# A six-stage decoder on one core: a turned down product in the experts, with edits to attention, mixing and routing

### Which function is being tuned?

```python
# L0_attn: 16 heads of 8
zn = layernorm(z) * ln_w + ln_b
q, k, v = split(zn @ W_qkv + b_qkv)
z = z + softmax(q k^T / sqrt(8)) v @ W_proj + b_proj
# L0_xattn
part1 = einsum('bld,ed->ble', x1, W1)
part2 = einsum('bld,ed->be', x2, W2) / x2.shape[1]
return part1 + part2[:, None, :] + b
# L0_ffn
scores = softmax(x @ gate_w.T)
topk_w, topk_i = top_k(scores, 2)
topk_w = topk_w / (topk_w.sum(-1) + 1e-20) * 2.5
g = silu(einsum('td,edf->etf', x, w_gate)) * einsum('td,edf->etf', x, w_up)
y = einsum('te,etd->td', combine, einsum('etf,efd->etd', g, w_down))
return y + swiglu(x, sw_gate, sw_up, sw_down)
# whole
x = layernorm(x + L0_attn(x)); x = layernorm(x + L0_xattn(x, ctx)); x = layernorm(x + L0_ffn(x))
# then L1_attn (a gated recurrence and an MLP), L1_xattn and L1_ffn, not touched
```

### What was edited?

Four edits come together. In attention, TensorE issues the first half's eight transposes of the probabilities before the three input products of a later sequence, not after them. In mixing, the product is computed transposed, one float32 matmul of 512 columns with `wxT` as weights; the context's means become a bias that ScalarE adds on the way out of PSUM, and four transposes turn the result back; the copies of `x_tok`, the broadcast means and the bias sum go, and the low parts of two weights move to GpSimd. In routing, two passes of maximum, mark and remove replace the comparison of all pairs, and the 32 transposes read `parts` directly. In the experts, ScalarE and GpSimd split each hidden chunk into two float32r parts; the down product becomes three float32r matmuls of 512 columns into `yT_ps`, three chunks behind; a group's result is copied, turned back by four transposes, and normalised later in the next group.

```diff
@@ -411,8 +411,6 @@
             def body(t, p):
                 i2, b2, i3, b3, i4, b4 = t - 2, t % 2, t - 3, (t - 3) % 2, t - 4, t % 2
-                if live(i4, NB):
-                    turn(i4, b4, 0)
                 if live(i3, NB):
                     scores(i3, b3, 1)
                 if live(i4, NB):
@@ -441,6 +439,8 @@
                                 last = nc.tensor.matmul(out[32 * j:32 * j + 32, cols], lhsT, probT[:, b, h, :],
                                                         start=(g == 0), stop=(g == 3))
                     last.then_inc(pv_ps, 1)
+                if live(i3, NB):
+                    turn(i3, b3, 0)
...
+            pool.wait_ge(part_s, 2)
+            nc.gpsimd.tensor_tensor(K.wup[1][:, 0:FF], K.wu[:], K.wup[0][:, 0:FF].bitcast(F32), ALU.subtract)
+            pool.wait_ge(part_s, 3)
+            nc.gpsimd.tensor_tensor(K.wdp[1][:], K.wd[:], K.wdp[0][:].bitcast(F32), ALU.subtract)
+
+            def body(t, p):
                 i, b = t - 2, p
                 if live(i, NG):
                     wait(pool, agg, i * 4 + 4)
...
-            for n, (w, parts) in enumerate(((K.wg, K.wgp), (K.wu, K.wup))):
-                dve.wait_ge(part_s, n + 1)
-                nc.vector.tensor_tensor(parts[1][:, 0:FF], w[:], parts[0][:, 0:FF].bitcast(F32), ALU.subtract)
...
-            dve.wait_ge(mean_s, 1)
-
-            def body(t, p):
-                i, b = t, p
-                if live(i, NG):
-                    wait(dve, xT_ps, i - 1)
-                    nc.vector.tensor_copy(xs[:, b], K.X[:, bass.ds(i * 4, 4), :]).then_inc(xs_s, 1)
+            dve.wait_ge(part_s, 1)
+            nc.vector.tensor_tensor(K.wgp[1][:, 0:FF], K.wg[:], K.wgp[0][:, 0:FF].bitcast(F32), ALU.subtract)
+
+            def body(t, p):
+                i, b = t - 3, (p - 3) % 2
+                if live(i, NG):
+                    wait(dve, rst, i + 1)
+                    for n in range(4):
+                        nc.vector.tensor_scalar(K.X[:, i * 4 + n, :], r[:, b, n], mv[:, b, n, 0:1],
+                                                rstd[:, b, n:n + 1], ALU.subtract, ALU.mult).then_inc(x_s, 1)
                 i, b = t - 2, p
...
+                    wait(dve, y_p, i + 1)
                     nc.vector.tensor_tensor(r[:, b], y_ps[:].rearrange("s (n d) -> s n d", n=4),
-                                            xb[:, b], ALU.add).then_inc(r_s, 1)
+                                            K.X[:, bass.ds(i * 4, 4), :], ALU.add).then_inc(r_s, 1)
...
-                i, b = t, p
-                if live(i, NG):
-                    wait(dve, y_s, i - 1)
-                    nc.vector.tensor_copy(mT[:, b].rearrange("d (n s) -> d n s", n=4),
-                                          mean_row[:, bass.ds(i * 4, 4)].unsqueeze(2).to_broadcast([D, 4, S])
-                                          ).then_inc(mT_s, 1)
-                i, b = t - 2, p
-                if live(i, NG):
-                    wait(dve, rst, i + 1)
-                    wait(dve, x2T_ps, i - 1)
-                    for n in range(4):
-                        nc.vector.tensor_scalar(x2s[:, b, n], r[:, b, n], mv[:, b, n, 0:1],
-                                                rstd[:, b, n:n + 1], ALU.subtract, ALU.mult).then_inc(x_s, 1)
-                if live(i, NG):
-                    wait(dve, x_s, i * 4 + 4)
-                    nc.vector.tensor_copy(K.X[:, bass.ds(i * 4, 4), :], x2s[:, b]).then_inc(X_s, 1)
...
-                if live(i, NG):
-                    wait(dve, lg_ps, i + 1)
-                    nc.vector.tensor_copy(K.logits[:, bass.ds(i * 4, 4), :],
-                                          logit_ps[:, 0:32].rearrange("s (n e) -> s n e", n=4)).then_inc(lg_s, 1)
...
+            nc.scalar.copy(K.wdp[0][:], K.wd[:]).then_inc(part_s, 1)
+
+            def body(t, p):
+                i, b = t - 1, (p - 1) % 2
+                if live(i, NG):
+                    if i == 0:
+                        wait(act, bias_s, 1)
+                    wait(act, yT_p, i + 1)
+                    wait(act, y_p, i - 1)
+                    for n in range(4):
+                        last = nc.scalar.activation(yT[:, b, n], yT_ps[:, S * n:S * n + S], ACT.Identity,
+                                                    bias=bias[:, i * 4 + n:i * 4 + n + 1])
+                    last.then_inc(yT_s, 1)
+                i, b = t, p
+                if live(i, NG):
+                    wait(act, xT_p, i + 1)
+                    wait(act, yT_p, i - 1)
+                    nc.scalar.copy(xT[:, b], turn_ps[:]).then_inc(xT_s, 1)
...
+                    wait(act, lg_p, i + 1)
+                    nc.scalar.copy(K.logits[:, bass.ds(i * 4, 4), :],
+                                   logit_ps[:, 0:32].rearrange("s (n e) -> s n e", n=4)).then_inc(lg_s, 1)
...
-            for n in range(NB):
-                last = nc.tensor.matmul(mean_ps[:, n:n + 1], K.CTX[:, n, :], inv[:, 0:1], start=True, stop=True)
-            last.then_inc(mean_p, 1)
-            pe.wait_ge(prep_s, 2)
...
-            def body(t, p):
+            def body(t, p):
+                i, b = t - 1, (p - 1) % 2
+                if live(i, NG):
+                    wait(pe, xT_s, i + 1)
+                    wait(pe, yT_s, i)
+                    nc.tensor.matmul(yT_ps[:], K.wxT[:, 0:128], xT[:, b], start=True, stop=True).then_inc(yT_p, 1)
+                i = t
+                if live(i, NG):
+                    wait(pe, xT_s, i)
+                    for n in range(4):
+                        last = nc.tensor.transpose(turn_ps[:, 128 * n:128 * n + 128], K.X[:, i * 4 + n, :], K.ident[:])
+                    last.then_inc(xT_p, 1)
+                if t == 0:
+                    context_means()
...
-                    wait(pe, xT_s, i + 1)
-                    wait(pe, mT_s, i + 1)
+                    wait(pe, yT_s, i + 1)
                     wait(pe, r_s, i)
                     for n in range(4):
-                        c = slice(128 * n, 128 * n + 128)
-                        nc.tensor.matmul(y_ps[:, c], xT[:, b, c], K.wxT[:, 0:128], start=True, stop=False)
-                        last = nc.tensor.matmul(y_ps[:, c], mT[:, b, c], K.wxT[:, 128:256], start=False, stop=True)
-                    last.then_inc(y_s, 1)
-                i = t
-                if live(i, NG):
-                    wait(pe, xs_s, i + 1)
-                    wait(pe, xT_s, i)
-                    for n in range(4):
-                        last = nc.tensor.transpose(turn_ps[:, 128 * n:128 * n + 128], xs[:, p, n], K.ident[:])
-                    last.then_inc(xT_ps, 1)
+                        last = nc.tensor.transpose(y_ps[:, 128 * n:128 * n + 128], yT[:, b, n], K.ident[:])
+                    last.then_inc(y_p, 1)
...
+            def context_means():
+
+                pe.wait_ge(K.wx_in, K.n_in[K.wx_in.name])
+                for n in range(2):
+                    nc.tensor.transpose(prep[:, 128 * n:128 * n + 128], K.wx[:, 128 * n:128 * n + 128], K.ident[:])
+                nc.tensor.transpose(prep[:, 256:264], K.gate_raw[:], K.ident[0:8, 0:8]).then_inc(prep_p, 1)
+                pe.wait_ge(K.ctx_in, K.n_in[K.ctx_in.name])
+                pe.wait_ge(pick_s, 1)
+                for n in range(NB):
+                    last = nc.tensor.matmul(mean_ps[0:NB, 0:D], pick[:, NB - 1 - n:2 * NB - 1 - n], K.CTX[:, n, :],
+                                            start=(n == 0), stop=(n == NB - 1))
+                last.then_inc(mean_p, 1)
+                pe.wait_ge(means_s, 1)
+                nc.tensor.transpose(mean_ps[:, 128:128 + NB], means[:], K.ident[0:NB, 0:NB]).then_inc(meanT_p, 1)
+                pe.wait_ge(prep_s, 1)
+                pe.wait_ge(meanT_s, 1)
+                nc.tensor.matmul(mean_ps[:, 256:256 + NB], K.wxT[:, 128:256], meanT[:], start=True, stop=True
+                                 ).then_inc(bias_p, 1)
...
-            then(nc.vector.tensor_tensor(e[:], prob[:], over(sum2[:]), ALU.mult))
-            for b in range(0, NB, 8):
-                j_ = e[:, b:b + 8].unsqueeze(2).to_broadcast([S, 8, NE, NE])
-                e_ = e[:, b:b + 8].unsqueeze(3).to_broadcast([S, 8, NE, NE])
-                nc.vector.tensor_tensor(gt[:, b:b + 8], j_, e_, ALU.is_gt)
-                then(nc.vector.tensor_tensor(eq[:, b:b + 8], j_, e_, ALU.is_equal))
-            then(nc.vector.tensor_tensor(eq[:].rearrange("s b e j -> s b (e j)"),
-                                         eq[:].rearrange("s b e j -> s b (e j)"),
-                                         K.tie[:].unsqueeze(1).to_broadcast([S, NB, NE * NE]), ALU.mult))
-            then(nc.vector.tensor_tensor(gt[:], gt[:], eq[:], ALU.add))
-            then(nc.vector.tensor_reduce(rank[:], gt[:], AX, ALU.add))
-            then(nc.vector.scalar_tensor_tensor(out=comb[:], in0=rank[:], scalar=1.5, in1=e[:],
-                                                op0=ALU.is_lt, op1=ALU.mult))
```

(200 more changed lines are left out.)

65 lines of the change are left out of this document (23 added, 42 removed).

### What does the profiler show before the change?

The page is one execution under the profiler, slowest core; times in us unless marked ns, Lnnn a source line. Parts: engine busy times, 40 slices in busy tenths (PEclk is TensorE's granted clock), DMA queues, the critical chain, the costliest instruction groups (busy, mean ns, idle before and its releaser), DMA issues. The chain is left out here.

```text
span 1891.0 us, 36528 instructions
## 1 busy us (share of the span) xinstructions
PE 1639.8 (87%) x12363; PEld 1171.1 (62%) x12393; DVE 1414.1 (75%) x3499; ACT 1059.2 (56%) x2760; POOL 886.6 (47%) x1241
## 2 busy tenths in 40 slices
PE   5888887579999976775999999999999999998565
PEld 3666667557777755662566666666666666666332
DVE  4777765755555558984998889888988898887586
ACT  3777771122222213333777777777777777775486
POOL 2444444200000013457766667666766666661287
PEclk9999996679999988996999999999999999999755
DMA  7200000000000000000000000000000000000000
GB/s 195 65 2 2 2 1 1 1 1 1 1 1 1 1 1 1 1 1 0 1 1 2 1 1 2 1 1 1 2 1 2 2 1 1 2 1 1 2 22 23
DMA packets 25898, 16.57 MB, mean 9 GB/s; under 512 B 4489, under 2 KB 25073, under 8 KB 25586
## 3 DMA queue, kind: packets, MB, share of 16 engines
q1 hardware_dynamic: 25714, 14.23, 2.8%
HBM read 12.13 MB, written 2.10 MB: 8 GB/s over the span
## 5 line engine op out<-in xcount | busy, mean ns | idle before, releaser
L1220 POOL TENSOR_TENSOR e_rs<-e_ssm,minus_half 128x8 f32<-128x8 f32 x192 | 339.8, 1770 | 16.0
L1387 ACT ACTIVATE e_prob<-psum,e_neg_max 128x256 f32<-128x256 f32 x512 | 235.9, 473 | 193.3 <-DVE e_neg_max L1272 131.6
L1272 DVE TENSOR_REDUCE e_neg_max<-psum 128x2 f32<-128x512 f32 x256 | 162.8, 677 | 75.8 <-PE psum L1465 75.8
L840 ACT ACTIVATE c_gate<-psum 128x512 f32<-128x512 f32 x112 | 67.0, 598 | 229.6 <-PE psum L850 229.6
L1218 POOL TENSOR_SCALAR e_ssm<-e_ss 128x8 f32<-128x8 f32 x192 | 58.4, 304 | 253.4 <-DVE e_ss L1292 253.3
L1506 PEld LDWEIGHTS psum<-ident,e_qk 128*128 128x128 f32 x768 | 93.7, 141 | 127.6 <-issue 121.0
L1482 PE MATMUL psum<-ident,e_prob 128*128 128x128 f32 x1024 | 161.9, 281 | 7.9 <-DVE e_probT L1278 7.7
L789 POOL TENSOR_TENSOR c_veps<-c_mv,eps 128x4 f32<-128x4 f32 x8 | 1.6, 202 | 326.4 <-DVE c_mv L823 326.4
L1286 DVE TENSOR_SCALAR e_prob<-e_prob,e_rden 128x256 f32<-128x256 f32 x512 | 146.9, 351 | 4.5
L371 ACT ACTIVATE a_prob<-psum,a_neg_max 128x128 f32<-128x128 f32 x512 | 142.1, 430 | 12.4 <-DVE a_neg_max L307 12.4
L1465 PE MATMUL psum<-e_kT,e_qT 64*128 64x256 f32 x1024 | 146.1, 404 | 0.0
(11 more groups left out here) (259 smaller groups left out, 3993.0 us busy)
## 6 DMA issues: line engine op xcount, KB each, us to landing
ctx_tok<-in_ctx SPq DMA_DIRECT2D x4, 512.0 KB, 8.3
out_dram<-f_xo SPq DMA_DIRECT2D x32, 64.0 KB, 1.5
x_tok<-in_x SPq DMA_DIRECT2D x4, 448.0 KB, 6.7
wkv<-in_L_xattn_Wkv SPq DMA_DIRECT2D x1, 1024.0 KB, 6.1
expert_of<-in_c_expert_of SPq DMA_DIRECT2D x1, 704.0 KB, 6.5
wg<-in_L_ffn_w_gate SPq DMA_DIRECT2D x1, 704.0 KB, 5.6
wu<-in_L_ffn_w_up SPq DMA_DIRECT2D x1, 704.0 KB, 6.8
wd<-in_L_ffn_w_down SPq DMA_DIRECT2D x1, 704.0 KB, 5.9
```

Source lines behind the costliest of these rows:

```text
L1220: nc.gpsimd.tensor_tensor(rs[:, c], ssm[:, c], K.half[:, 0:8], ALU.pow).then_inc(rs_s, 1)
L1272: nc.vector.tensor_reduce(neg_max[:, b4, h0:h0 + 3:2], score[odd][:].rearrange("q (h k) -> q h k", h=2), AX, ALU.max, negate=True).then_in ...
L1387: last = nc.scalar.activation(prob[:, b4, h], score[odd][:, 256 * n:256 * n + 256], ACT.Exp, bias=neg_max[:, b4, h:h + 1], accum_out=den[: ...
```

### What were the times without the change?

| what | value |
|---|---|
| time, median of 3 (range) | 1889.94 us (1889.88 to 1891.68) |
| profiled execution: own time, span | 1892.81 us, 1891.0 us |
| busy PE, DVE, ACT, POOL | 87%, 75%, 56%, 47% |
| self attention, about | 0 to 284 us, one step 8.02 us |
| context mixing, about | 284 to 368 us, one step 6.84 us |
| routing, about | 368 to 394 us |
| experts, about | 394 to 704 us |
| PE busy in 40 to 160 us (attention) | 107.6 of 120 us |
| PE busy in 430 to 505 us (experts) | 70.6 of 75 us |
| ScalarE idle before the copies of L378, all 64 | 59.3 us, ended by TensorE's L408 |

### What happened to the run time?

Faster: a run takes 3.7% less time than it did.

The changed kernel takes 1820.56 us (median of 4, 1820.17 to 1821.98) against 1890.81 us (1889.88 to 1892.14): ratio 0.9625, 95% interval 0.961 to 0.9639, 70.3 us less. The prediction was 1830 us, 60 us less.

What follows compares the result with a forecast made beforehand. Each touched stage sets its own time: attention bound by a loop, mixing by TensorE and VectorE alternating, routing by VectorE, experts by TensorE. Savings 21 + 18 + 9 + 12 = 60 us give 1830 us, range 1806 to 1858 us.

Steps and rivals of the forecast that it cites:

- The experts' term: Experts stage: TensorE is bound; cheaper down product and less waiting, minus turning back and a longer tail, save 12 us net.
- the group's wait: Experts: TensorE's wait for VectorE's sum at each group, 14.1 us in all, mostly goes.
- the cheaper product: Experts: three float32r matmuls cost 0.88 us against 1.07 us a down chunk; only 0.05 us of each counted, 6 us.
- turning back and a longer tail: Experts: turning the result back and a longer tail cost 7 us.
- The attention term: Attention: input products leave the loop, TensorE becomes the limit; 0.7 us over some 30 steps, 21 us saved.
- Mixing: Mixing stage: half the product and three VectorE copies a group go; step from 6.84 to about 5.2 us, 18 us saved.
- Routing: Routing stage: serial on VectorE; long passes go, about eleven of 256 elements come; 9 us saved.
- The strongest way to end slower: Experts: GpSimd's subtraction and VectorE's multiplications delay each other, 62 us more, about 1904 us; chance of any slower result 0.05.

### Why the sum was nearly right and its terms were not

**The main cause of the 70 us is the experts stage, 38.2 us shorter (305.8 to 267.6 us), from two things of about the same size.** First, TensorE no longer waits at each group's start for VectorE to read the last group's sum. Given a second PSUM bank, and nothing else, the kernel before took 1872.85 us instead of 1893.12 (its median in that series), and its experts 284.1 us: 21.7 us. Second, the down product of three float32r matmuls is shorter than float32: with the product turned and deferred as in the change, but in float32, the kernel took 1836.21 us and its experts 285.7 us, 18.1 more than the change. Between 284.1 and 285.7 us lies the turning, 1.6 us net, which is within what this stage moves with unchanged code (267.6 to 270.4 us in three runs). So -21.7 + 1.6 - 18.1 = -38.2 us.

**That the sum came out near is luck.** The experts gave 26 us more than forecast, mixing 4.7 more, attention 17.5 less; the errors cancelled in part.

**The experts' term, forecast at 12 us, had the right mechanism and two sizes too small.** The prediction priced the group's wait at its idle time, 14.1 us. Behind four of the seven waits of 2.0 us the products then ran at a lower granted clock (0.89 in the 15 us around one, 1.00 before and behind). A group took 34.6 us without the wait, 36.8 us with it, and 38.4 us where the clock fell too; removing the waits gave 21.7 us.

The other size is the cheaper product: the prediction counted 0.05 us a chunk, 6 us in all, since busy times overlap. The distance between equal instructions of neighbouring chunks, which it did not read, is 2.52 us with float32 products of 128 columns and 2.31 with float32r parts; over all chunks that makes some 24 us, an estimate. Most of it is the float32r form: against one turned float32 product (2.49 us) it saves 0.18 us a chunk, 112 x 0.18 = 20 us, of which the stage as a whole shows 18.1.

The third size, 7 us for turning back and a longer tail, was about right: between -21.7 - 24 and the measured -38.2 us lie 7 to 8 us. The Trainium skill's page "FP8 and Floating Point Precision", section "TensorE Precision Notes", says that true float32 takes four passes through the array. By that rule three float32r matmuls, if each is one pass, save one; at this trace's 0.23 us for such a matmul of 512 columns that is 0.23 us a chunk, an estimate, where 0.18 us was measured.

**The attention term, forecast at 21 us, is the step that failed.** The argument was: the input products, 0.77 us, stand in the loop that sets a step; behind the transposes they leave it, and TensorE's own work becomes the limit. The products left that loop, yet a step went from 8.02 to 7.88 us only, and the stage gave 3.5 us. VectorE takes its instructions in the program's order, and had three operations that wait for those products ahead of the reciprocal that feeds TensorE's output product. Moving the products later moved the reciprocal too; TensorE waited 0.30 us for its result, and a new loop ran through VectorE's order. With the reciprocal moved ahead of those three operations a step took 7.31 us, attention 273.9 instead of 288.0 us, and the kernel 1804.46 us. A step is then 0.71 us below the 8.02 of before, the 0.7 us that was forecast. The prediction looked at TensorE's and ScalarE's order and took VectorE's time from its busy share. The sign was in the timeline before, where VectorE already waited for the input products:

```profile
158.31 0.75 DVE L321 SCALAR_TENSOR_TENSOR a_kmask<-psum,cols,head_mask 128x512 f32<-128x512 f32 x1 [1.53 <-PE psum L450]
```

(Attention's end moves by some 3 us from run to run with unchanged code, 284.9 to 288.0, so the small gain of 3.5 us is better read from the step.) No run moved the reciprocal alone in the kernel before, so what it gives without the earlier transposes is not shown.

**Mixing, forecast at 18 us, gave 22.7.** The mechanism was partly another. A step fell from 6.84 to 4.30 us, where 5.2 was forecast from copies and products; after the change:

```profile
324.36 0.69 DVE L552 TENSOR_TENSOR b_r<-psum,x_tok 128x512 f32<-128x512 f32 x1
...
328.66 0.69 DVE L552 TENSOR_TENSOR b_r<-psum,x_tok 128x512 f32<-128x512 f32 x1
```

What the forecast left out is that GpSimd's bias addition had blocked VectorE: in six of the eight groups one of the four normalisations took 1.30 us where the others take 0.34. With an unused addition of that size put back into the changed kernel, one normalisation took 1.31 us again, a step 5.26 us, and mixing 61.9 instead of 54.4 us. So in the changed kernel that one GpSimd instruction is worth 7.5 us; in the kernel before, six slow normalisations make about 6 of the 22.7 us, an estimate. Another 6.4 us lie ahead of the first sum `b_r` (21.2 us from the stage's start before, 14.8 after). How the rest divides between copies and half the product was not parted by a run. The Trainium skill's page "SBUF — State Buffer", section "Who interferes with whom", says that a VectorE instruction in a 2-port mode, which a `tensor_scalar` such as this normalisation can enter, contends with GpSimd: whoever issues first gets the shared pair of ports for the whole instruction, and the other fully blocks. The trace agrees: the normalisation that started 0.06 us after the addition ended only 0.08 us behind it, 1.29 us later. Which mode it ran in, no run here shows.

**Routing gave the forecast 9.0 us, in part by luck.** Choosing the two experts, the serial chain that was priced from like operations of the same trace, gave 7.3 us (14.3 us before, 7.0 after). The other 1.8 us came behind it, where the transposes read `parts` directly; the argument had no price for that.

**The strongest way to end slower did not come.** The fear was that GpSimd's subtraction and VectorE's multiplications delay each other in the experts. The multiplications read one operand from PSUM and kept 0.69 us each beside a running subtraction of 1.30 us:

```profile
400.61 1.29 POOL L796 TENSOR_TENSOR c_hid_part<-wg,c_hid_part 128x512 fp32r<-128x512 f32 x1 [1.10 <-ACT c_hid_part L853]
400.88 0.69 DVE L823 TENSOR_TENSOR wg<-wu,psum 128x512 f32<-128x512 f32 x1
```

The normalisations of that stage, with both ends in SBUF, did suffer, 829 ns each beside the subtractions instead of 341 before, but nothing waits for them there.

What stays open: the 1.3 us that the untouched stages grew, why the clock fell behind four waits of seven, and how the rest of mixing divides.

### What carries over to other kernels?

When an operation is moved within one engine's order, look at what each other engine has queued in order behind its result: an operation that doesn't need the result, but stands behind one that does, moves as well. Price a change to a steady loop by the distance between equal instructions in neighbouring rounds, not by busy times. Price a wait of TensorE above its idle time, if the granted clock of the stretch behind it is lower than elsewhere, and look at every such wait, not at one.

### What did the runs show of the hardware beyond the expected?

- A wait of 2.0 us can be enough to lower TensorE's granted clock, but need not be: it fell behind four of seven equal waits, from 1.00, the higher of its two levels (2.4 GHz), to 0.50 (1.2 GHz) between 440 and 442 us. The up product behind that wait took 1.49 us, against 0.84 us at 1.00; at 443.69 us, 5.8 us after the wait's end, it took 0.84 us again.
- GpSimd's block on VectorE went by operands: 1.30 us for one normalisation of 128 elements with SBUF on both sides, no change for multiplications of 512 elements that read one operand from PSUM (0.69 us).
- In mixing, the granted clock differed between kernels (0.68 before, 0.75 with the added GpSimd instruction, 0.88 after), but it did not set the step: with the added instruction a step took 5.26 us at 0.50 and at 1.00.
